# Score mask written into PSUM by ScalarE, GpSimd's scaling ahead of its centring, and a reordered opening, in a LayerNorm, per-token attention and ternary FFN layer on eight cores

## The chip, the cores and the metric

The kernel runs on the 8 cores of one Trainium2 chip. Each core takes 2048 of the 16384 tokens and all the weights; the cores exchange nothing. The metric is the device time in microseconds of the slowest core. Three runs of the kernel before gave 1245.57 (median), 1242.75 and 1245.89.

Engines are named as in the profile: PE is TensorE (PEld its weight loads), DVE is VectorE, ACT is ScalarE, POOL is GpSimd, SP is SyncE, which here only issues DMAs.

## The reference

```
xn = (x - mean(x)) / sqrt(var(x) + 1e-5)            # over the 2048 features
q, k, v = xn @ wq.T, xn @ wk.T, xn @ wv.T           # 16 heads of 128
# rope on q and k: position by position the same rotation
scores  = einsum('bshd,bstd->bsht', q, k) / sqrt(128)   # heads of ONE token against each other: 16 x 16
attn    = softmax(scores) @ v                       # per token
w_scale = max(mean(|wf|), 1e-6);  wfq = clip(round(wf / w_scale), -1, 1)
a_scale = max(|xn|);              xq  = clip(round(xn * 127 / a_scale), -127, 127)
out = x + attn @ wo.T + (xq @ wfq.T) * w_scale * a_scale / 127
```

q and k of one token get the same rotation, which leaves their scores unchanged, so the kernel leaves it out.

## The kernel before

A core's 2048 tokens are two halves h = 0, 1 of 1024. Each half goes through projections SQ, SK, SV (q, k, v), SO (the output projection) and SF (the ternary FFN), in the order (0,SQ) (0,SK) (0,SV) (1,SQ) (1,SK) (1,SV) (0,SO) (0,SF) (1,SO) (1,SF). A stage is 32 groups `n`: 16 blocks of 128 output features (`ob`) by 2 blocks of 512 tokens (`t`). A group is sixteen 128x128 by 128x512 matmuls into one of four banks `mm` (`project`, L427), which VectorE or ScalarE evicts. Five weight buffers W are filled by GpSimd's DMAs (`w_load`, L846) as the groups that used them end.

Attention of a half is 32 batches of 32 tokens. It runs inside another stage: that of half 0 in (1,SQ), that of half 1 in (0,SO). A batch's scores are 128x512 (four groups of 8 tokens, 16 heads each, against the same 8 tokens and 16 heads); all pairs of different tokens are masked with -1e30. Two banks `sc` hold scores. In slot s (group s of the stage) TensorE does, in this order: `scores` of batch s+2, `turn` of batch s (transposes of weights and values, L466 and L469), `mix` of batch s-1 (L479), then `project`. The first two batches' scores, exponentials and scalings are done in the last block of the SV stage before.

`scores` opens the bank with a full-width matmul of the identity and the mask (L446, start=True), then adds four 128x128 products (L450). There are 64 such mask matmuls.

In slot s VectorE does the row maxima of batch s+2 (L620), copies the turned batch s out of PSUM (L636), waits for the exponentials of batch s+2 and takes the reciprocal of their sums (L629). In (1,SQ) it then reduces or quantises a piece of wf (L570; L593, L596) and evicts every second group (L609). In (0,SO) it does `o_out(s-1)` (L673, PSUM plus SBUF) and `quantise_tile(s-1)`: a multiply of two SBUF operands (L648), the rounding (L651) and the clamp (L653), in a single buffer `tb[0]` in half 0.

ScalarE does the exponentials of batch s+2 (L793, four with a sum each), the copy of the mixed batch s-1 (L802) and, in (1,SQ), the eviction of every second group.

GpSimd does in (0,SO), in the written order: `centre_residual(0,s)` (L874), which waits for VectorE's `quantise_tile(s-1)` since the buffer is single; `norm(s+2)`, the scaling of the exponentials (L860), which waits for the reciprocal; every second slot a weight load.

The opening (0 to 53 us) loads x in tiles of 128 tokens on SP's queue, one after the other. Per tile VectorE does the moments (L517, L522) and, inside the next tile's moments behind their first piece, `shift` (L527); ScalarE does `deviation` (L736, L739) and `normalise` (L747); TensorE transposes (L399), VectorE and ScalarE each copy half of them out (`turned_tokens`: L532, L752). The first projection needs four tiles. The five first weight loads all wait for tile 2 (L884 in the source of before).

Of the kernel before, what the change touches and what calls it, by code (L numbers as in the profile page):

```python
# [102 lines left out]
def build_nc():  # L103
# [23 lines left out]
    def sem(name):  # L127
        return st.enter_context(nc.semaphore(name))
# [89 lines left out]
    a_xf = [sem(f"a_xf{i}") for i in range(2)]  # L218
    a_xt = sem("a_xt")
    a_ev = sem("a_ev")  # L220
    a_exp = sem("a_exp")
    a_av = sem("a_av")
    g_norm = sem("g_norm")
# [167 lines left out]
    def tensor_prog(e):  # L391
# [39 lines left out]
        def scores(h, b):  # L431
            n = h * NBATCH + b
            if b == 0:
                for g in range(4):
                    k = INDEX[h, SK, NOB - 1, 1] - g
                    e.wait_ge(evictor(k), EVICTED[k])
                    k = INDEX[h, SQ, NOB - 1, 1] - g
                    e.wait_ge(evictor(k), EVICTED[k])
                if h == 0:
                    e.wait_ge(d_mask, 16)  # L440

                    e.wait_ge(v_xt, 8)
                    e.wait_ge(a_xt, 8)
            if n >= 2:
                e.wait_ge(a_exp, n - 1)
            e.matmul(sc[b % 2][:], ident[:], maskn[:], start=True, stop=False,  # L446
                     skip_group_check=True)
            for j in range(4):
                g = b * 4 + j
                m = e.matmul(sc[b % 2][:, j * 128:(j + 1) * 128],  # L450
                             QA[h][:, g * 128:(g + 1) * 128],
                             KV3[:, b, 0, j * 128:(j + 1) * 128],
                             start=False, stop=True, skip_group_check=True)
            m.then_inc(p_sc, 1)
# [58 lines left out]
    def vector_prog(e):  # L513
        def moments(a):
            e.wait_ge(d_x[a % 8], 16 * (a // 8 + 1))
            for c in range(4):
                e.bn_stats(stats[:, a % 4, c * 6:(c + 1) * 6],  # L517
                           xsub(a)[:, c * 512:(c + 1) * 512]).then_inc(v_st, 1)
                if c == 0 and 2 <= a < 8:
                    shift(a - 1)  # L520
            e.wait_ge(v_st, 5 * a + 4)
            e.bn_aggr(mv[:, a, :], stats[:, a % 4, :]).then_inc(v_st, 1)  # L522
# [154 lines left out]
        for a in range(10):  # L677
            if a < 8:
                moments(a)
            if a == 0 or a == 7:  # L680
                shift(a)
            if a >= 2:
                turned_tokens(a - 2)
            if a == 6:
                evict(1)
            if a == 8:
                evict(3)
# [45 lines left out]
    def scalar_prog(e):  # L733
# [32 lines left out]
        def evict(n):  # L766
# [10 lines left out]
            else:  # L777
                e.activation(qk_out(h, stg_, ob, t), bank_view(n, stg_), AF.Copy  # L778
                             ).then_inc(a_ev, 1)

        def exponent(h, b):
            n = h * NBATCH + b
            e.wait_ge(v_mx, n + 1)
            if n == 0:

                e.wait_ge(v_xn, 32)
                e.wait_ge(v_wa, 10)
            if n >= 3:
                e.wait_ge(p_tr, n - 2)
            if n >= 4:  # L790
                e.wait_ge(v_rs, n - 3)
            for j in range(4):
                m = e.activation(Abuf[b % 3][:, j * 128:(j + 1) * 128],  # L793
                                 sc[b % 2][:, j * 128:(j + 1) * 128], AF.Exp,
                                 bias=nmax[:, n % 4, j:j + 1],
                                 accum_out=sums[:, n % 4, j:j + 1])
            m.then_inc(a_exp, 1)
# [9 lines left out]
        e.preload_act_table_set("natural_log_exp_and_others")  # L807
        e.wait_ge(g_init, 2)
        for a in range(9):
            if a < 8:  # L810
                deviation(a)
                normalise(a)
            if a >= 1:
                turned_tokens(a - 1)
            if a == 4:
                evict(0)
            if a == 6:
                evict(2)
            if a == 8:
                evict(4)  # L820
        normalise_fp32(0)
        for n, (h, stg_, ob, t) in enumerate(GROUPS):
# [4 lines left out]
                normalise_fp32(MOM_AT[n])  # L827
            if stg_ == SV and ob == NOB - 1:
                exponent(h, t)
            if (h, stg_) in ATT_STAGE:  # L830
                ah, s = ATT_STAGE[h, stg_], 2 * ob + t
                if s + 2 < NBATCH:
                    exponent(ah, s + 2)
                if s >= 1:
                    mixed(ah, s - 1)
            if ON_ACT[n] and n not in (0, 2, 4):
                evict(n)
            if (h, stg_) in ATT_STAGE and ob == NOB - 1 and t == 1:
# [2 lines left out]
    def gpsimd_prog(e):  # L841
# [39 lines left out]

        e.memset(epsc[:], EPS).then_inc(g_init, 1)
        e.memset(ones, 1.0).then_inc(g_init, 1)
        e.wait_ge(d_x[2], 16)  # L884
        for u in range(NW):
            w_load(u)
        for n, (h, stg_, ob, t) in enumerate(GROUPS):
            if n in XN_AT:
                centre_tile(XN_AT[n])
            if stg_ == SV and ob == NOB - 1:  # L890
                norm(h, t)
            if stg_ == SO:
                centre_residual(h, 2 * ob + t)
            if (h, stg_) in ATT_STAGE:
                s = 2 * ob + t
                if s + 2 < NBATCH:
                    norm(ATT_STAGE[h, stg_], s + 2)
            if stg_ == SF:
                s = 2 * ob + t
                if s >= 1:  # L900
                    add_y(h, s - 1)
                if s == NBATCH - 1:
                    add_y(h, s)
# [53 lines left out]
```

## Time and profile before

| what | value |
|---|---|
| median of three runs | 1245.57 us |
| profiled execution | 1245.03 us, span 1243.2 us on core 2, the slowest |
| spans of cores 0 to 7 | 1238.1, 1242.2, 1243.2, 1240.6, 1238.9, 1243.0, 1240.7, 1242.1 us |
| granted TensorE clock | 0.998 to 1.000 on all cores |
| PE busy | 1190.3 us, 96% of the span |
| DVE busy | 567.9 us, 46% |
| POOL busy | 352.8 us, 28% |
| ACT busy | 255.1 us, 21% |
| HBM read and written | 230.85 MB and 25.20 MB, 206 GB/s |

Times in the rows are from the start of core 2's span unless a group says otherwise. A matmul's row shows longer than its pace (a 128x512 matmul shows 0.38 us, one follows the other after 0.216), since they are pipelined. A few matmul records are missing. The bracket at the end of a row of the timeline is the idle time of the engine ahead of it and what ended it. The 1.8 us between span and time lie outside the span.

### The profile page before, as it was taken

What the parts mean: (1) busy time and instruction counts of PE and PEld (TensorE: products, weight loads), DVE (VectorE), ACT (ScalarE), POOL (GpSimd) and SP (SyncE); (2) the same over time, 40 slices, a digit from 0 to 9 for tenths busy, and PEclk for the clock granted to TensorE, in tenths of its full rate; (3) what the DMA queues carried; (4) which work ended last, traced back from release to release, by engine and by line L of the source; (5) the groups of instructions that cost most, each with busy time, mean ns of one, the idle gap of its engine ahead of it and who ended that gap; (6) DMA issues with size and microseconds to landing.
All of it is one profiled execution on the core that took longest, in us unless ns stands there. A gap on an engine that the chain in (4) does not pass through costs nothing.

```text
span 1243.2 us, 18439 instructions; the slowest of 8 cores (1238.1 to 1243.2 us)
## 1 busy us (share of the span) xinstructions
PE 1190.3 (96%) x6232; PEld 575.2 (46%) x6338; DVE 567.9 (46%) x857; ACT 255.1 (21%) x748; POOL 352.8 (28%) x358
## 2 busy tenths in 40 slices
PE   2999999999999999999999999999999999999998
PEld 2444444444445555444444445555444444444443
DVE  6368312222436665643434216677632218984221
ACT  5555300000014545300000014433300000000000
POOL 1010012322323233111111114544433334543333
PEclk9999999999999999999999999999999999999999
DMA  9499555557987876899989754445354579643442
GB/s 266 95 226 242 104 108 114 124 115 171 189 167 176 161 176 132 177 224 180 203 174 199 154 101 103 103 103 119 102 158 144 159 147 241 127 136 119 146 159 76
DMA packets 64122, 190.14 MB, mean 153 GB/s; under 512 B 7584, under 2 KB 7712, under 8 KB 61984
## 3 DMA queue, kind: packets, MB, share of 16 engines
q0 software_dynamic: 18432, 67.12, 34.2%
q1 hardware_dynamic: 45600, 121.85, 31.8%
q8 instruction: 53, 0.87, 0.3%
q14 instruction: 37, 0.30, 0.1%
HBM read 230.85 MB, written 25.20 MB: 206 GB/s over the span
## 4 chain that ended last, share of the span: by engine, by line
PE 79%; issue 6%; DVE 5%; DMA 5%; POOL 3%; ACT 1%; SPq 0%; DVEq 0%; POOLq 0%; ACTq 0%
PE mm L427 76%; POOL G L860 2%; DMA KV<-x 2%; DVE G L648 2%; DMA BA<-wf 1%; DVE G L651 1%; DVE R L653 1%; DMA G<-xr 1%; POOL G L874 1%; DMA KV<-xr 1%; ACT G L793 1%; PE tr L466 0%; DMA G<-wf 0%; PE sc L450 0%; PE av L479 0%
## 5 line engine op out<-in xcount | busy, mean ns | idle before, releaser
L427 PE MATMUL mm<-R,W 128*128 128x512 bf16 x5029 | 1112.5, 380 | 13.5 <-ACT R L752 5.3
L427 PEld LDWEIGHTS mm<-R,W 128*128 128x128 bf16 x5120 | 498.0, 98 | 597.9 <-issue 13.8
L612 DVE CAST KV<-mm 128x512 bf16<-128x512 f32 x64 | 44.3, 691 | 254.7 <-PE mm L427 254.7
L665 DVE SCALAR_TENSOR_TENSOR G<-mm,wsc,S 128x512 f32<-128x512 f32 x64 | 48.1, 751 | 169.6 <-PE mm L427 169.3
L793 ACT ACTIVATE G<-sc,nmax 128x128 bf16<-128x128 f32 x256 | 90.7, 366 | 163.2 <-DVE nmax L620 152.8
L778 ACT ACTIVATE KV<-mm 128x512 bf16<-128x512 f32 x64 | 38.2, 597 | 385.2 <-PE mm L427 385.2
L874 POOL TENSOR_TENSOR G<-KV,BA 128x512 f32<-128x512 f32 x60 | 77.5, 1292 | 122.7 <-DVE R L653 109.5
L880 POOL TENSOR_TENSOR KV<-KV,G 128x512 f32<-128x512 f32 x60 | 75.9, 1266 | 120.0 <-DVE G L665 119.9
L860 POOL TENSOR_TENSOR G<-G,rsum 128x512 bf16<-128x512 bf16 x64 | 67.6, 1056 | 103.7 <-DVE rsum L629 103.7
L846 POOL DMA_DIRECT2D W<-wv x32 | 24.3, 759 | 169.7 <-PE mm L427 169.7
L846 POOL DMA_DIRECT2D W<-wk x32 | 22.0, 687 | 166.5 <-PE mm L427 166.5
L648 DVE TENSOR_TENSOR G<-G,BB 128x512 f32<-128x512 f32 x64 | 63.6, 993 | 0.0
L846 POOL DMA_DIRECT2D W<-wq x32 | 18.0, 565 | 132.5 <-PE mm L427 118.8
L793 ACT ACTIVATION_READ_ACCUMULATOR G<-sc,nmax 128x1 f32 x256 | 52.0, 203 | 0.0
L620 DVE TENSOR_REDUCE nmax<-sc 128x4 f32<-128x512 f32 x64 | 43.8, 685 | 10.4 <-PE sc L450 9.7
L629 DVE RECIPROCAL rsum<-sums 128x4 f32<-128x4 f32 x64 | 11.4, 178 | 80.9 <-ACT G L793 47.5
L563 DVE TENSOR_TENSOR R<-G,BB 128x512 bf16<-128x512 f32 x32 | 24.6, 776 | 49.4 <-POOL G L853 49.4
L517 DVE BATCH_NORM_STATS2 stats<-KV 128x6 f32<-128x512 f32 x64 | 40.0, 681 | 12.8 <-DMA KV<-x 12.8
L673 DVE TENSOR_TENSOR KV<-mm,KV 128x512 f32<-128x512 f32 x60 | 41.3, 689 | 6.8 <-POOL G L874 3.4
L636 DVE COPY G<-tr 128x1024 bf16<-128x1024 bf16 x64 | 43.6, 680 | 0.4 <-PE tr L469 0.4
L853 POOL TENSOR_TENSOR G<-G,BA 128x512 f32<-128x512 f32 x32 | 41.1, 1288 | 3.4 <-DMA G<-xr 2.9
L802 ACT ACTIVATE R<-av 128x512 bf16<-128x512 f32 x64 | 38.9, 608 | 13.7 <-PE av L479 13.7
(62 smaller groups left out, 570.7 us busy)
## 6 DMA issues: line engine op xcount, KB each, us to landing
G<-wf SPq DMA_DIRECT2D x37, 512.0 KB, 7.2
KV<-x SPq DMA_DIRECT2D x16, 1024.0 KB, 11.5
W<-wq POOLq DMA_DIRECT2D x32, 512.0 KB, 9.7
W<-wk POOLq DMA_DIRECT2D x32, 512.0 KB, 7.8
W<-wv POOLq DMA_DIRECT2D x32, 512.0 KB, 7.8
W<-wo POOLq DMA_DIRECT2D x32, 512.0 KB, 6.3
W<-wfq SPq DMA_DIRECT2D x32, 512.0 KB, 3.6
KV<-xr SPq DMA_DIRECT2D x60, 256.0 KB, 4.9
```

The costliest lines, as they stand in the source:

```text
L427: m = e.matmul(mm[n % 4][:], W[u % NW][:, c * 128:(c + 1) * 128], mov, start=(c == 0), stop=(c == KC - 1))
L612: e.tensor_copy(qk_out(h, stg_, ob, t), bank_view(n, stg_)).then_inc(v_ev, 1)
L620: e.tensor_reduce(nmax[:, n % 4, :], sc[b % 2][:].rearrange("p (j c) -> p j c", c=128), axis=AX.X, op=ALU.max, negate=True).then_inc(v_mx, 1)
L636: e.tensor_copy(ATV[b % 2], tr[:]).then_inc(v_tr, 1)
L648: e.tensor_tensor(buf, buf, BB[:, t * 512:(t + 1) * 512], ALU.mult).then_inc(v_dq, 1)
L665: e.scalar_tensor_tensor(tb[s % 2], mm[n % 4][:], wsc[:, 0:1], S[:, (s % 2) * 512:(s % 2 + 1) * 512], ALU.mult, ALU.mult).then_inc(v_ev, 1)
L673: e.tensor_tensor(y_tile(s), mm[n % 4][:], y_tile(s), ALU.add).then_inc(v_ev, 1)
L793: m = e.activation(Abuf[b % 3][:, j * 128:(j + 1) * 128], sc[b % 2][:, j * 128:(j + 1) * 128], AF.Exp, bias=nmax[:, n % 4, j:j + 1], accum ...
L846: e.dma_start(out=W[u % NW][:], in_=w_in[stg_][u % NOB]).then_inc(d_w[u % NW], 16)
L860: e.tensor_tensor(A, A, rsum[:, n % 4, :].unsqueeze(2).to_broadcast([128, 4, 128]), ALU.mult).then_inc(g_norm, 1)
L874: e.tensor_tensor(tb[s % 2 if h else 0], y_tile(s), BA[:, (s % 2) * 512:(s % 2 + 1) * 512], ALU.add).then_inc(g_d, 1)
L880: e.tensor_tensor(y_tile(s), y_tile(s), tb[s % 2], ALU.add).then_inc(g_y, 1)
```

## The change

Three things are changed.

The mask. Only batches 0 and 1 still open their bank with the mask matmul. For every batch n from 2 on, ScalarE copies the mask from SBUF into the bank (`mask_bank`), once the exponentials of batch n-2 have read it; TensorE waits for that copy and not for the exponentials, and adds the four products to it. ScalarE does the copy of batch s+4 in slot s, behind the exponentials of s+2 and the copy of s-1.

GpSimd. In the stages with an attention, `norm(s+2)` is written ahead of `centre_residual(s)`. That bears on (0,SO) alone; (1,SQ) has no centring and (1,SO) no attention.

The opening. VectorE and ScalarE copy out the fourth block's transposes (a = 3) ahead of the fifth block's moments and normalising, and the shift of block 3 comes ahead of tile 4. The five first weight loads wait for tiles 1, 3, 4, 5 and 6, one each, and no longer all for tile 2.

```diff
--- before.py
+++ after.py
@@ -218,6 +218,7 @@
     a_xf = [sem(f"a_xf{i}") for i in range(2)]
     a_xt = sem("a_xt")
     a_ev = sem("a_ev")
+    a_mk = sem("a_mk")
     a_exp = sem("a_exp")
     a_av = sem("a_av")
     g_norm = sem("g_norm")
@@ -436,15 +437,17 @@
                     e.wait_ge(evictor(k), EVICTED[k])
                     k = INDEX[h, SQ, NOB - 1, 1] - g
                     e.wait_ge(evictor(k), EVICTED[k])
-                if h == 0:
-                    e.wait_ge(d_mask, 16)
-
-                    e.wait_ge(v_xt, 8)
-                    e.wait_ge(a_xt, 8)
-            if n >= 2:
-                e.wait_ge(a_exp, n - 1)
-            e.matmul(sc[b % 2][:], ident[:], maskn[:], start=True, stop=False,
-                     skip_group_check=True)
+            if n == 0:
+                e.wait_ge(d_mask, 16)
+
+                e.wait_ge(v_xt, 8)
+                e.wait_ge(a_xt, 8)
+            if n < 2:
+
+                e.matmul(sc[n][:], ident[:], maskn[:], start=True, stop=False,
+                         skip_group_check=True)
+            else:
+                e.wait_ge(a_mk, n - 1)
             for j in range(4):
                 g = b * 4 + j
                 m = e.matmul(sc[b % 2][:, j * 128:(j + 1) * 128],
@@ -516,7 +519,7 @@
             for c in range(4):
                 e.bn_stats(stats[:, a % 4, c * 6:(c + 1) * 6],
                            xsub(a)[:, c * 512:(c + 1) * 512]).then_inc(v_st, 1)
-                if c == 0 and 2 <= a < 8:
+                if c == 0 and 2 <= a < 8 and a != 4:
                     shift(a - 1)
             e.wait_ge(v_st, 5 * a + 4)
             e.bn_aggr(mv[:, a, :], stats[:, a % 4, :]).then_inc(v_st, 1)
@@ -677,9 +680,15 @@
         for a in range(10):
             if a < 8:
                 moments(a)
-            if a == 0 or a == 7:
+            if a == 3:
+                turned_tokens(1)
+            if a in (0, 3, 7):
                 shift(a)
-            if a >= 2:
+            if a == 3:
+
+                turned_tokens(2)
+                turned_tokens(3)
+            elif a == 2 or a >= 6:
                 turned_tokens(a - 2)
             if a == 6:
                 evict(1)
@@ -778,6 +787,11 @@
                 e.activation(qk_out(h, stg_, ob, t), bank_view(n, stg_), AF.Copy
                              ).then_inc(a_ev, 1)
 
+        def mask_bank(n):
+
+            e.wait_ge(a_exp, n - 1)
+            e.activation(sc[n % 2][:], maskn[:], AF.Copy).then_inc(a_mk, 1)
+
         def exponent(h, b):
             n = h * NBATCH + b
             e.wait_ge(v_mx, n + 1)
@@ -807,10 +821,12 @@
         e.preload_act_table_set("natural_log_exp_and_others")
         e.wait_ge(g_init, 2)
         for a in range(9):
+            if a == 4:
+                turned_tokens(3)
             if a < 8:
                 deviation(a)
                 normalise(a)
-            if a >= 1:
+            if a >= 1 and a != 4:
                 turned_tokens(a - 1)
             if a == 4:
                 evict(0)
@@ -827,12 +843,15 @@
                 normalise_fp32(MOM_AT[n])
             if stg_ == SV and ob == NOB - 1:
                 exponent(h, t)
+                mask_bank(h * NBATCH + t + 2)
             if (h, stg_) in ATT_STAGE:
                 ah, s = ATT_STAGE[h, stg_], 2 * ob + t
                 if s + 2 < NBATCH:
                     exponent(ah, s + 2)
                 if s >= 1:
                     mixed(ah, s - 1)
+                if s + 2 < NBATCH and ah * NBATCH + s + 4 < 2 * NBATCH:
+                    mask_bank(ah * NBATCH + s + 4)
             if ON_ACT[n] and n not in (0, 2, 4):
                 evict(n)
             if (h, stg_) in ATT_STAGE and ob == NOB - 1 and t == 1:
@@ -881,20 +900,20 @@
 
         e.memset(epsc[:], EPS).then_inc(g_init, 1)
         e.memset(ones, 1.0).then_inc(g_init, 1)
-        e.wait_ge(d_x[2], 16)
         for u in range(NW):
+            e.wait_ge(d_x[(1, 3, 4, 5, 6)[u]], 16)
             w_load(u)
         for n, (h, stg_, ob, t) in enumerate(GROUPS):
             if n in XN_AT:
                 centre_tile(XN_AT[n])
             if stg_ == SV and ob == NOB - 1:
                 norm(h, t)
-            if stg_ == SO:
-                centre_residual(h, 2 * ob + t)
             if (h, stg_) in ATT_STAGE:
                 s = 2 * ob + t
                 if s + 2 < NBATCH:
                     norm(ATT_STAGE[h, stg_], s + 2)
+            if stg_ == SO:
+                centre_residual(h, 2 * ob + t)
             if stg_ == SF:
                 s = 2 * ob + t
                 if s >= 1:
```

## Rows read from the trace of the kernel before

**Rows 1.** timeline of PE in stage (1,SQ): start us, us, engine line, names [idle <-releaser]

```profile
404.08 0.38 PE L446 MATMUL sc<-maskn,ident_s 128*128 128x512 bf16 x1
404.30 0.39 PE L450 MATMUL sc<-KV,R 128*128 128x128 bf16 x4
408.64 0.38 PE L446 MATMUL sc<-maskn,ident_s 128*128 128x512 bf16 x1
```

**Rows 2.** timeline of DVE in (0,SO): first and last row maximum, and one slot

```profile
750.10 0.69 DVE L620 TENSOR_REDUCE nmax<-sc 128x4 f32<-128x512 f32 x1 [2.21 <-PE sc L450]
...
802.94 0.18 DVE L629 RECIPROCAL rsum<-sums 128x4 f32<-128x4 f32 x1 [1.28 <-ACT G L793]
...
803.72 0.68 DVE L648 TENSOR_TENSOR G<-G,BB 128x512 f32<-128x512 f32 x1
...
805.38 0.68 DVE L620 TENSOR_REDUCE nmax<-sc 128x4 f32<-128x512 f32 x1
...
890.72 0.68 DVE L620 TENSOR_REDUCE nmax<-sc 128x4 f32<-128x512 f32 x1
```

**Rows 3.** timeline of POOL and PE in the same slot of (0,SO)

```profile
805.61 1.26 POOL L874 TENSOR_TENSOR G<-KV,BA 128x512 f32<-128x512 f32 x1 [2.92 <-DVE R L653]
...
806.83 1.04 POOL L860 TENSOR_TENSOR G<-G,rsum 128x512 bf16<-128x512 bf16 x1
...
808.13 0.38 PE L466 MATMUL tr<-ident_s,G 128*128 128x128 bf16 x4 [0.44 <-POOL G L860]
```

**Rows 4.** timeline, (1,SQ) and slot 0 of (0,SO): waits on a load and on DVE

```profile
455.68 1.22 DVE L570 TENSOR_REDUCE S<-BA 128x1 f32<-128x1024 f32 x1 [2.45 <-DMA BA<-wf]
...
517.98 0.38 PE L466 MATMUL tr<-ident_s,G 128*128 128x128 bf16 x4 [1.51 <-DVE G L636]
...
745.42 0.38 PE L466 MATMUL tr<-ident_s,G 128*128 128x128 bf16 x4 [0.61 <-DVE KV L612]
```

**Rows 5.** groups of instructions: line, names and shapes, xcount, busy us, mean ns, idle before

```profile
L778 ACT ACTIVATE KV<-mm 128x512 bf16<-128x512 f32 x64 | 38.2, 597 | 385.2 <-PE mm L427 385.2
```

**Rows 6.** timeline: POOL's scaling after the reciprocal; L648 beside POOL, twice

```profile
477.14 0.18 DVE L629 RECIPROCAL rsum<-sums 128x4 f32<-128x4 f32 x1 [1.64 <-ACT G L793]
...
477.48 1.03 POOL L860 TENSOR_TENSOR G<-G,rsum 128x512 bf16<-128x512 bf16 x1 [2.90 <-DVE rsum L629]
...
897.18 1.04 POOL L860 TENSOR_TENSOR G<-G,rsum 128x512 bf16<-128x512 bf16 x1
...
897.93 0.83 DVE L648 TENSOR_TENSOR G<-G,BB 128x512 f32<-128x512 f32 x1
...
1035.69 1.27 POOL L874 TENSOR_TENSOR G<-KV,BA 128x512 f32<-128x512 f32 x1 [1.76 <-DVE R L653]
1036.06 1.44 DVE L648 TENSOR_TENSOR G<-G,BB 128x512 f32<-128x512 f32 x1
```

**Rows 7.** timeline of the opening, all engines

```profile
11.31 2.47 DVE L517 BATCH_NORM_STATS2 stats<-KV 128x6 f32<-128x512 f32 x4 [0.81 <-DMA KV<-x]
...
14.93 2.81 POOL L846 DMA_DIRECT2D W<-wq  x5 [13.63 <-DMA KV<-x]
...
25.75 1.87 PE L399 MATMUL sc<-ident_s,G 128*128 128x128 bf16 x16 [2.15 <-ACT G L747]
...
28.41 0.69 DVE L517 BATCH_NORM_STATS2 stats<-KV 128x6 f32<-128x512 f32 x1 [2.17 <-DMA KV<-x]
...
32.89 6.18 PE L427 MATMUL mm<-R,W 128*128 128x512 bf16 x15 [5.27 <-ACT R L752]
...
44.14 0.68 DVE L517 BATCH_NORM_STATS2 stats<-KV 128x6 f32<-128x512 f32 x1
...
52.22 1.06 PE L399 MATMUL sc<-ident_s,G 128*128 128x128 bf16 x16
```

**Rows 8.** DMA queues from 40 to 42 us: kind, packets, MB, share of 16 engines

```profile
q1 hardware_dynamic: 56, 0.06, 13.0%
```

**Rows 9.** timeline of PE on core 5: the same transposes as 52.22

```profile
51.20 1.06 PE L399 MATMUL sc<-ident_s,G 128*128 128x128 bf16 x16
```

## The prediction, made before the changed kernel was run

> **What bounds the kernel now.** I read the page first: TensorE is busy 96% of the span (the table above), so an instruction taken off TensorE is worth its pace wherever nothing else is late. Then the timeline by stage, to find where something else is late. A slot is one group of sixteen projection matmuls with the attention work attached to it.
>
> In stage (1,SQ) the mask matmul starts 0.22 us before the first score matmul, a slot is 4.56 us long, and TensorE shows no idle time in it [rows 1]: TensorE bounds this stage. In stage (0,SO) it does not. The row maxima of slots 1 and 29 start at 750.10 and 890.72, 28 slots apart, so a slot is 5.02 us [rows 2]. VectorE sets that. From row maximum to row maximum (800.37 to 805.38) it runs the maximum and the copy of the turned weights, waits 1.28 us for ScalarE's exponentials of the very batch whose maximum it just took, then runs the reciprocal at 802.94, o_out, the multiply L648 at 803.72, L651, L653, and goes straight to the next maximum at 805.38, for which the scores were done long before. Nothing in this loop waits for TensorE or GpSimd. TensorE's wait for GpSimd's scaling, 0.44 us at 808.13 [rows 3], is what a faster engine shows when the loop beside it is slower: the reader is to see that the releaser named there is not what bounds the stage.
>
> **The change, part by part.** The sum is made against the profiled execution, 1245.03 us, which lies 0.54 us under the median of 1245.57.
>
> *The mask matmuls.* 62 of 64 go, each worth 0.216 us (a slot is 4.56 us for 16 projection matmuls, 16 quarter-width ones that cost about four more, and this one: 21 at one pace). All 62 would be 13.4 us. Those of slots 0 of both attention stages save nothing, since the next thing is a transpose that waits for VectorE's cast of the last V unit, 0.61 us at 745.42 [rows 4]. In (1,SQ), slots 1 to 25 save their 25. Slots 26 to 29 do not: there the quantisation of wf makes VectorE the late one, and TensorE waits for it 1.51 us at 517.98 [rows 4]. Then two in stage (1,SV) and the one of slot 1 of (0,SO), ahead of the maximum at 750.10, which waited for scores [rows 2]. All later ones lie beside VectorE's own 5.02 us loop and save nothing. Sum: 28 x 0.216 = **6.0 us saved**; bounds 0.6 (if (1,SQ) keeps its pace, a rival below) and 13.4.
>
> *The mask copies.* 62 copies of 128x512 into a bank go onto ScalarE. No row shows such a copy; the nearest is its eviction of 128x512 at 597 ns [rows 5]. I bound it between that half again and that twice over, 0.3 to 1.2 us, and take 0.6. In (1,SQ) ScalarE then does the exponentials (about 1.4 us, by VectorE's 1.28 of waiting for them [rows 2]), one av copy, one eviction in every second slot and one mask copy, three times 0.6: 3.2 us of a 4.34 us slot. The copy stands behind the exponentials and the av copy, so it delays only the eviction, whose bank is wanted again four slots later, and TensorE asks for the bank two slots later. Hidden, cost 0; it would begin to cost from a copy of about 1.7 us on.
>
> *GpSimd's order in (0,SO).* Before, the scaling of batch s+2 is queued behind centring tile s, which waits for VectorE's L653 (805.61, 2.92 us idle); so it runs at 806.83 to 807.87 and falls into VectorE's 1.28 us wait for the exponentials [rows 3]. After, it waits for the reciprocal alone. In (1,SQ), where it has nothing ahead of it, it starts 0.34 us after the reciprocal and takes 1.03: it ends 1.37 us after the reciprocal's start [rows 6]. L648 starts 0.78 us after the reciprocal and takes 0.68 [rows 2], so the two now overlap by 0.59 us. Both read only from SBUF, and the rows say what that does: beside the same scaling L648 took 0.83 in place of 0.68 and ended at 898.76, 0.54 after it; beside the centring it took 1.44 and ended at 1037.50, again 0.54 after it [rows 6]. So L648 will end 0.54 us after the scaling: 1.37 + 0.54 = 1.91 after the reciprocal, in place of 0.78 + 0.68 = 1.46. That is 0.45 us in a loop with no slack, in the 29 slots 1 to 29: 13.2 us. Slot 30 gives back the 0.15 it pays now. **13.0 us lost**; bounds 0 and 29 x 0.76 = 22 (the whole extension beside the centring). TensorE's own wait of 0.44 goes, but its next ones (the turned weights from VectorE, the av copy from ScalarE) follow VectorE's loop, so nothing comes back. Centring keeps its place behind L653, and the weight loads queued behind it on GpSimd wait for a projection that ended long before.
>
> The Trainium skill, "SBUF — State Buffer", section "SBUF: two separate sides", speaks against this part: VectorE with two SBUF inputs and a GpSimd operation that reads SBUF take one port pair as an exclusive lock for the whole instruction, whoever starts first, and the other blocks entirely. Taken literally, L648 would do its full 0.68 after the scaling: as an estimate 0.59 us a slot, 17 us in all, and 1254.8 in place of my sum. The trace agrees that it blocks, but with 0.54 after the end.
>
> *The opening.* Now the fourth block's copy on ScalarE stands behind normalising the fifth, which waits for VectorE at a tile that lands at 28.41; the first projection starts at 32.89, though the transposes were done at 27.62. After, ScalarE's copy runs at 27.7 to 28.7 and the projection starts near 29.2: 3.7 us earlier [rows 7]. Next late is x. The first weight load is issued when tile 1 has landed (11.31) and not tile 2 (14.93) [rows 7], so it takes its half of the DMA engines up to 3.6 us longer, and the last tile, whose traffic has ended by 40 us (13% left, the mask) [rows 8], lands up to 1.8 us later, near 42.1. From that tile's statistics (44.14) to the last transposes (52.22) the chain VectorE, ScalarE, TensorE takes 8.1 us [rows 7]: 50.2 after, 2.0 saved on core 2. Core 5, whose span is only 0.2 shorter, has its last transposes at 51.20 [rows 9] and saves 1.0. The slowest core so saves **1.2 us**; bounds -1 (last weight lands late) and 3.7.
>
> Sum: 1245.03 - 6.0 + 13.0 - 1.2 = **1250.8 us**. With the softer terms (savings 5 to 9, loss 12 to 14) this case alone spans 1248 to 1254.
>
> **The rivals.**
>
> *The overlap costs nothing* (the scaling and L648 interleave, or the scaling slips past it). Then 1245.03 - 7.2 = 1237.8 us. It decides from 7.2 / 29 = 0.25 us a slot: below that the kernel is faster. For it: only one row shows this scaling beside L648, at its tail. Against it: the two rows of different GpSimd work give the same 0.54, and the row of 1.44 is one of 20 of 1.44 to 1.46 among the 32 of stage (1,SO). Chance 0.13.
>
> *TensorE's wait for GpSimd is the bound of (0,SO)*, as its rows suggest. Then its slots fall to 4.34 us, 30 x 0.67 = 20 us more: 1218 us. Against it: VectorE's loop closes without TensorE. Chance 0.03.
>
> *Loads bound (1,SQ)*. Each half unit of wf must arrive within two slots, which shrink from 9.12 to 8.69 us; VectorE already waited 2.45 us for one at 455.68 [rows 4]. If the stage keeps 4.56 us a slot, 25 x 0.216 = 5.4 us come back: 1256.2 us. Against it: of the 22 reads of wf in this stage only three waited on this core, this one longest, and TensorE has the slack of a queued slot between such a wait and its own. Chance 0.08.
>
> **How the numbers follow.** My forecast has 0.76. A measurement can tell about 0.3% from no change: the bounds are 1241.8 and 1249.3. Of the 0.76, 0.61 lies over 1249.3 and 0.15 under it, where the opening or the masks give more than I take. Slower: 0.61 + 0.08 = 0.69. Same: 0.15. Faster: 0.13 + 0.03 = 0.16. The likeliest case's own range is 1248 to 1254. To leave out no more than 0.2 the range takes in the rival without a loss: 1237 to 1256.
>
> **What would show it.** In (0,SO), L648 at about 1.13 us in place of 0.68, ending 0.54 after GpSimd's scaling, and 5.47 us from maximum to maximum; GpSimd's scaling 0.3 us behind the reciprocal; no idle of TensorE under GpSimd's name there, but under VectorE's or ScalarE's. In (1,SQ), slots of 4.34 us. In the opening, the first projection near 29.2 and the last transposes near 50.2. I am wrong if L648 stays at 0.68, or if slots in (0,SO) stay at 5.02.

## The result, and the profile after

| | before | after |
|---|---|---|
| median (lowest to highest) of 4 runs each | 1245.09 us (1242.75 to 1245.89) | 1252.59 us (1252.09 to 1253.93) |
| profiled execution | 1245.03 us | 1253.93 us |
| its slowest core | core 2, 1243.2 us | core 6, 1252.4 us |
| PE busy | 1190.3 us, 96% | 1188.0 us, 95% |
| DVE busy | 567.9 us | 581.1 us |
| ACT busy | 255.1 us | 285.8 us |

The changed kernel is slower: the ratio of the times is 1.0065, with a 95% interval of 1.0048 to 1.0082. The forecast was 1250.8 us. In some executions one of the chip's two dies runs at a lower granted clock (0.96 to 0.97 on average) and takes some per cent longer, so such executions are left out below, or the four cores of the other die are compared.

Six marks, read off the timelines, cut the two profiled executions into stretches. Each row gives the length on the slowest core of each, and then the difference that I had predicted.

| stretch | before, core 2 | after, core 6 | difference | predicted |
|---|---|---|---|---|
| start to the last transposes of x | 52.22 | 53.04 | +0.8 | -1.2 |
| to slot 0 of (1,SQ) | 320.59 | 320.59 | 0.0 | 0 |
| slot 0 to slot 31 of (1,SQ) | 145.17 | 139.82 | -5.4 | -5.4 |
| to the row maximum of slot 1 of (0,SO) | 232.12 | 233.16 | +1.0 | -0.6 |
| to that of slot 29 | 140.62 | 153.17 | +12.6 | +12.6 |
| to the end | 352.48 | 352.62 | +0.1 | +0.3 |

The sum is +9.2 us of span, and +5.7 by the predicted column. The profiled execution is 1.3 us over the median of its kernel; the medians differ by 7.5 us. The table compares two different cores; on average over all eight the five differences that are not zero are +0.9, -6.3, -0.9, +12.6 and +0.8, together +7.2 us.

**The stage (0,SO)**, first. The timeline of the changed kernel on core 6, for one slot (start us, us, engine line, names, idle ahead and releaser), with the rows that answer to [rows 2] and [rows 3]. The lines have moved by three for VectorE (L629 is L632, L648 is L651, L651 is L654, L653 is L656, L620 is L623, L673 is L676), and L860 is L879.

```profile
803.94 0.18 DVE L632 RECIPROCAL rsum<-sums 128x4 f32<-128x4 f32 x1 [1.28 <-ACT G L807]
804.11 0.69 DVE L676 TENSOR_TENSOR KV<-mm,KV 128x512 f32<-128x512 f32 x1
804.12 0.62 ACT L793 ACTIVATE sc<-maskn 128x512 f32<-128x512 bf16 x1
804.26 1.04 POOL L879 TENSOR_TENSOR G<-G,rsum 128x512 bf16<-128x512 bf16 x1 [1.58 <-DVE rsum L632]
...
804.40 0.38 PE L482 MATMUL av<-G 128*128 128x128 bf16 x4 [0.99 <-ACT R L816]
...
804.72 1.13 DVE L651 TENSOR_TENSOR G<-G,BB 128x512 f32<-128x512 f32 x1
...
806.83 0.68 DVE L623 TENSOR_REDUCE nmax<-sc 128x4 f32<-128x512 f32 x1
```

The scaling starts 0.32 us behind the reciprocal and ends at 805.30. The multiply (now L651) starts beside it, takes 1.13 us in place of 0.68, and ends at 805.85, 0.55 after it. The o_out ahead of it, with one operand from PSUM, keeps its 0.69 us beside the same scaling. The maximum before this slot started at 801.37, so the slot is 5.46 us where it was 5.02; between the maxima of slots 1 and 29 it is 5.47 on average.

The groups of instructions of the changed kernel (count, busy us, mean ns, idle ahead) give the multiply and the mask copy as sums.

```profile
L651 DVE TENSOR_TENSOR G<-G,BB 128x512 f32<-128x512 f32 x64 | 78.0, 1219 | 0.0
L793 ACT ACTIVATE sc<-maskn 128x512 f32<-128x512 bf16 x62 | 38.4, 620 | 0.5
```

The multiply's group was 63.6 us before (993 ns each), so 14.4 us came in, while VectorE's busy time as a whole grew by 13.2. The mask copy is 620 ns each, and nothing waits for it.

TensorE's waits in the changed kernel (us in all, times, longest) show who is named in place of GpSimd.

```profile
PE av L482 <- ACT R L816: 26.7, 29, 1.0
PE mm L428 <- DVE R L656: 2.3, 1, 2.3
PE tr L469 <- DVE G L639: 2.2, 1, 2.2
```

The 25 waits for GpSimd's scaling are gone, and for ScalarE's copy of the mixed batch there are 29 waits where there were 3. That copy stands behind the exponentials, which wait for the row maximum: the name differs, the bound is VectorE's loop both times.

**The stage (1,SQ).** The timeline of TensorE, two slots in a row, where [rows 1] stood:

```profile
403.60 0.39 PE L453 MATMUL sc<-KV,R 128*128 128x128 bf16 x4
...
407.95 0.39 PE L453 MATMUL sc<-KV,R 128*128 128x128 bf16 x4
```

A slot opens with the score products and is 4.35 us long, 0.21 less than before. Near the end of the stage core 6 loses some of it again. This is its timeline on VectorE and TensorE:

```profile
509.96 0.75 DVE L596 TENSOR_SCALAR BB<-BA,wsc 128x1024 bf16<-128x1024 f32 x1 [2.82 <-DMA BA<-wf]
...
513.45 0.38 PE L469 MATMUL tr<-ident_s,G 128*128 128x128 bf16 x4 [2.18 <-DVE G L639]
...
514.11 5.30 PE L428 MATMUL mm<-R,W 128*128 128x512 bf16 x16
```

VectorE waits 2.82 us for a piece of wf. The turned batch is queued behind that on VectorE, so TensorE waits 2.18 us. Its next sixteen projection matmuls then take 5.30 us where they take 3.6 elsewhere. The windows view of the same core (busy time of PE, PEld, DVE, ACT and POOL, granted clock, DMA share, GB/s) says why:

```profile
505.00:513.00 8.00, 5.28 (x33) 2.38 (x30) 3.80 (x7) 3.68 (x12) 1.57 (x2) 1.00 0.84 192
513.00:516.00 3.00, 2.56 (x18) 1.49 (x19) 2.84 (x4) 0.60 (x1) 0.00 (x0) 0.75 0.97 292
516.00:519.00 3.00, 3.00 (x11) 1.10 (x10) 0.68 (x1) 0.00 (x0) 0.00 (x0) 0.68 0.76 171
519.00:522.00 3.00, 3.00 (x18) 1.50 (x17) 1.95 (x3) 0.60 (x1) 0.53 (x1) 1.00 0.78 128
```

Behind the idle time the granted clock is 0.75 and 0.68 of full for six microseconds: for part of them TensorE ran at its lower level, 1.2 in place of 2.4 GHz. On core 6 this makes the fourth stretch 233.2 us long, 1.0 us more than before. On the seven other cores it is 231.5. Core 7 waits at the same place for 1.20 us and keeps a granted clock of 1.00.

The change did not bring this wait. In the kernel before, VectorE waits for the same piece of wf on all eight cores, 1.71 to 3.08 us, and TensorE behind it for 1.07 to 2.40 us. These are the longest ones (core 5, timeline of VectorE and TensorE):

```profile
513.55 0.75 DVE L593 TENSOR_SCALAR BB<-BA,wsc 128x1024 bf16<-128x1024 f32 x1 [3.08 <-DMA BA<-wf]
...
517.04 0.38 PE L466 MATMUL tr<-ident_s,G 128*128 128x128 bf16 x4 [2.40 <-DVE G L636]
...
517.71 5.30 PE L427 MATMUL mm<-R,W 128*128 128x512 bf16 x16
```

There too a group takes 5.30 us, and the granted clock is 0.66 from 517 to 522 us. Before, the fourth stretch is 233.8 us on cores 1 and 5, which lost clock so, and 232.1 on the six others. In the changed kernel the wait of TensorE is 0 to 2.18 us.

**The opening.** The timeline of the changed kernel, core 6:

```profile
29.69 5.34 PE L428 MATMUL mm<-R,W 128*128 128x512 bf16 x16 [1.26 <-ACT R L761]
...
43.83 0.69 DVE L520 BATCH_NORM_STATS2 stats<-KV 128x6 f32<-128x512 f32 x1 [3.12 <-DMA KV<-x]
...
47.24 1.01 PE L400 MATMUL tr<-ident_s,G 128*128 128x128 bf16 x8 [2.71 <-ACT G L756]
...
48.90 4.30 PE L428 MATMUL mm<-R,W 128*128 128x512 bf16 x16
53.04 1.06 PE L400 MATMUL sc<-ident_s,G 128*128 128x128 bf16 x16
```

The projection starts 3.2 us earlier than in [rows 7], but VectorE waits 3.12 us for the last tile of x, TensorE runs dry for 2.71 us, and then works slower. The windows of the same core:

```profile
44.60:47.20 2.60, 0.00 (x0) 0.00 (x0) 2.09 (x5) 2.41 (x2) 0.00 (x0) 0.94 0.08 17
47.20:49.00 1.80, 1.76 (x17) 1.79 (x18) 0.07 (x1) 1.46 (x4) 0.00 (x0) 0.50 0.00 0
49.00:52.90 3.90, 3.90 (x17) 1.64 (x16) 1.33 (x3) 3.00 (x2) 0.00 (x0) 0.83 0.00 0
```

The clock is at 0.50 behind the idle time, which is the lower level throughout. Cores 0 and 2 show the same (granted clock 0.83 from 44 to 54 us, with a wait of 2.37 us on core 0), the other five 1.00. One of these five is core 4, whose wait is as long as core 0's:

```profile
47.09 0.61 PE L400 MATMUL tr<-ident_s,G 128*128 128x128 bf16 x8 [2.37 <-ACT G L756]
...
51.60 1.05 PE L400 MATMUL sc<-ident_s,G 128*128 128x128 bf16 x16
```

From the last tile's statistics to the last transposes it takes 7.9 us on the five cores at full clock and 9.2 to 9.4 on cores 0, 2 and 6. So the lower clock costs 1.3 to 1.5 us here, and whether it comes is not decided by the length of this wait alone.

### The profile page after: what moved, and what is told of

Its sections match the earlier page's. It is cut to its first block, busy times and chain, and to the rows that moved or that the text cites. A ratio compares the mean times of both kernels' runs of the same rounds, so it can differ in the third digit from the quotient of the medians.

```text
span 1252.4 us, 18549 instructions; the slowest of 8 cores (1244.7 to 1252.4 us)
## 1 busy us (share of the span) xinstructions
PE 1188.0 (95%) x6276; PEld 571.1 (46%) x6276; DVE 581.1 (46%) x857; ACT 285.8 (23%) x810; POOL 351.4 (28%) x358
## 4 chain that ended last, share of the span: by engine, by line
PE 79%; DVE 7%; DMA 4%; ACT 4%; issue 4%; DVEq 0%; SPq 0%; POOL 0%; ACTq 0%; POOLq 0%
PE mm L428 77%; ACT G L807 4%; DMA KV<-x 3%; DVE G L651 3%; DVE nmax L623 2%; DVE G L654 1%; DMA G<-xr 1%; PE tr L469 1%; PE sc L453 1%; DMA G<-wf 1%; PE tr L472 1%; PE av L482 1%; POOL G L893 0%; SPq L268 0%; DVE R L656 0%
## 5 line engine op out<-in xcount | busy, mean ns | idle before, releaser
L879 POOL TENSOR_TENSOR G<-G,rsum 128x512 bf16<-128x512 bf16 x64 | 67.5, 1054 | 136.9 <-DVE rsum L632 133.9
L651 DVE TENSOR_TENSOR G<-G,BB 128x512 f32<-128x512 f32 x64 | 78.0, 1219 | 0.0
L482 PE MATMUL av<-G 128*128 128x128 bf16 x256 | 24.6, 218 | 27.1 <-ACT R L816 26.7
L632 DVE RECIPROCAL rsum<-sums 128x4 f32<-128x4 f32 x64 | 11.4, 178 | 81.9 <-ACT G L807 81.9
L623 DVE TENSOR_REDUCE nmax<-sc 128x4 f32<-128x512 f32 x64 | 43.8, 684 | 5.7 <-PE sc L453 4.5
L676 DVE TENSOR_TENSOR KV<-mm,KV 128x512 f32<-128x512 f32 x60 | 41.3, 689 | 7.0 <-POOL G L893 4.6
L816 ACT ACTIVATE R<-av 128x512 bf16<-128x512 f32 x64 | 38.8, 606 | 14.6 <-PE av L482 14.4
```

The source lines that it names most:

```text
L623: e.tensor_reduce(nmax[:, n % 4, :], sc[b % 2][:].rearrange("p (j c) -> p j c", c=128), axis=AX.X, op=ALU.max, negate=True).then_inc(v_mx, 1)
L651: e.tensor_tensor(buf, buf, BB[:, t * 512:(t + 1) * 512], ALU.mult).then_inc(v_dq, 1)
L676: e.tensor_tensor(y_tile(s), mm[n % 4][:], y_tile(s), ALU.add).then_inc(v_ev, 1)
L879: e.tensor_tensor(A, A, rsum[:, n % 4, :].unsqueeze(2).to_broadcast([128, 4, 128]), ALU.mult).then_inc(g_norm, 1)
```

## The experiments

**The four parts by themselves.** The first four kernels put the change together anew: everything but GpSimd's order, GpSimd's order alone, the mask alone, the opening alone (turns and loads). What is compared is the slowest of cores 0 to 3, with a median of 1243.3 us for the kernel before (five executions).

The edit of the first, against the changed kernel (the second is its reverse, against the kernel before):

```diff
+            if stg_ == SO:
+                centre_residual(h, 2 * ob + t)
             if (h, stg_) in ATT_STAGE:
                 s = 2 * ob + t
                 if s + 2 < NBATCH:
                     norm(ATT_STAGE[h, stg_], s + 2)
-            if stg_ == SO:
-                centre_residual(h, 2 * ob + t)
```

> The changed kernel with GpSimd's old order (centring ahead of the scaling) in (0,SO). Theory V (VectorE's loop bounds (0,SO), and L648 with its two SBUF operands is blocked by the scaling beside it): L648 back at 0.68 us, 5.02 us from row maximum to row maximum, 13 us less than the changed kernel, 1239.6 us. Rival S (ScalarE's mask copies lengthen (0,SO), since TensorE waits for ScalarE's av copy in the changed kernel): the period stays at 5.46 us, 1252.6 us. Rival G (GpSimd's order gives TensorE something, and the loss is elsewhere): slower than the changed kernel, 1257 us or more.

> The kernel before with GpSimd's new order alone (scaling ahead of centring), mask matmuls kept. Theory V: L648 at 1.13 us, period 5.46 us, 13 us more than before, 1258 us. Rival S: the period stays at 5.02 us, 1245 us. Rival G (TensorE's wait for GpSimd's scaling was the bound of (0,SO)): slots of 4.56 us, 14 us less, 1231 us.

The third and fourth need no diff of their own: they are the hunks of the change's diff on a_mk, the mask matmul and `mask_bank`, and those on the opening and the first five loads.

> The kernel before with the mask copies alone. Theory V: 28 of 62 mask matmuls were on the path; slots of (1,SQ) at 4.34 us, (0,SO) at 5.02 us as before; 6 to 7 us less than before, 1238.5 us. Rival (all 62 count): 13.4 us less, 1231.7 us. Rival S: (0,SO) slower than 5.02 us, no gain or a loss.

> The kernel before with the new opening alone (order of copies and the five weight loads). First projection near 29.3 to 30.7 us in place of 31.9 to 32.9. Theory X (the earlier weight loads make the last x tile land later, TensorE idles ahead of the transposes that need it and its granted clock falls): last transposes at 51 to 54 us, the slowest core 0 to 2 us longer than before, 1245 to 1247 us. Rival (the earlier start is kept): 3 us less, 1242 us.

| kernel | slowest of cores 0 to 3, median | difference of the means, 95% | slot of (0,SO) | (1,SQ), slot 0 to 31 | last transposes |
|---|---|---|---|---|---|
| before | 1243.3 | | 5.02 | 144.6 | 51.1 |
| all but the order | 1238.9 | -4.4 (-6.7 to -2.1) | 5.02 | 137.6 | 52.4 |
| order alone | 1257.5 | +14.0 (+12.6 to +15.4) | 5.48 | 144.9 | 50.8 |
| mask alone | 1238.3 | -4.7 (-6.8 to -2.5) | 5.02 | 139.4 | 51.1 |
| opening alone | 1242.8 | +0.5 (-1.1 to +2.2) | 5.02 | 144.6 | 51.4 |

(The three stretches are means over cores 0 to 3 of one profiled execution each, from the timelines.)

The order alone carries the loss. The kernel with it shows the same rows without a mask copy anywhere (timeline of VectorE and GpSimd, core 1):

```profile
800.43 0.18 DVE L629 RECIPROCAL rsum<-sums 128x4 f32<-128x4 f32 x1 [1.29 <-ACT G L793]
...
800.77 1.03 POOL L860 TENSOR_TENSOR G<-G,rsum 128x512 bf16<-128x512 bf16 x1 [0.87 <-DVE rsum L629]
801.21 1.14 DVE L648 TENSOR_TENSOR G<-G,BB 128x512 f32<-128x512 f32 x1
```

The multiply ends at 802.35, again 0.55 behind the scaling. The mask alone gives 5.2 us in (1,SQ) and 4.7 in all, less than the 6 to 7 that I expected of it, though the interval takes in 6. The opening as a whole is worth nothing that these runs can tell.

**What of the scaling blocks the multiply?** Three kernels replace GpSimd's scaling of batches 2 to 31 of half 1. One scales only half of the columns; one fills the weights with a constant; one does four fills, so that the last still runs when the multiply starts. They so leave out half or all of the scaling of these batches. The edits, in this order:

```diff
+            if h == 1 and b >= 2:
+                e.tensor_tensor(A[:, 0:2, :], A[:, 0:2, :],
+                                rsum[:, n % 4, 0:2].unsqueeze(2).to_broadcast([128, 2, 128]),
+                                ALU.mult).then_inc(g_norm, 1)
+                return
...
+            if h == 1 and b >= 2:
+                e.memset(Abuf[b % 3], 0.0625).then_inc(g_norm, 1)
+                return
...
+            if h == 1 and b >= 2:
+                e.wait_ge(g_norm, n)
+                e.memset(stats[:], 0.0625)
+                e.memset(colsT[:], 0.0625)
+                e.memset(mv[:], 0.0625)
+                e.memset(Abuf[b % 3], 0.0625).then_inc(g_norm, 1)
+                return
```

> The changed kernel, with GpSimd scaling only the first half of the columns of each batch from 2 on in half 1 (the other half is left unscaled, so the output is not the reference's). Theory V with the port (L648 ends 0.54 us after a scaling that still runs when it starts): the scaling ends about 0.85 us after the reciprocal's start, L648 starts at 0.78 and ends by 1.46 as when alone, 0.68 to 0.75 us long; period 5.02 us, 12 to 13 us less than the changed kernel. Rival (what costs is that the scaling starts there at all, or its place in the queue, not how long it lies beside L648): L648 stays at 1.13 us, period 5.46 us.

> The changed kernel, with GpSimd filling each batch's weights from 2 on in half 1 with a constant (a memset of the same 128x512 bf16, which reads nothing) in place of scaling them, so the output is not the reference's. Theory V with the port as reads (both sides read SBUF): L648 at 0.68 us beside the fill, period 5.02 us. Rival (any GpSimd operation beside it blocks L648, by its write or by being there): L648 ends 0.54 us after the fill's end, over 0.68 us if the fill takes over 0.4 us.

Half the scaling: 1239.21 us, ratio 0.9951 (0.9934 to 0.9968) to the kernel before. Its timeline, core 4:

```profile
802.61 0.60 POOL L880 TENSOR_TENSOR G<-G,rsum 128x256 bf16<-128x256 bf16 x1 [0.86 <-DVE rsum L632]
803.05 0.71 DVE L651 TENSOR_TENSOR G<-G,BB 128x512 f32<-128x512 f32 x1
```

The scaling ends at 803.21, the multiply at 803.76, 0.55 later. By its own length it would have ended at 803.73. So it pays 0.03 us, though it started beside the scaling as before: the price goes by where the scaling ends, and is no fixed one for having met it. The slot is 5.05 us.

One fill: 1238.88 us, ratio 0.995 (0.9932 to 0.9968). This run cannot tell. The fill is so short that it is over before the multiply could suffer (timeline, core 6):

```profile
801.36 0.52 POOL L880 MEMSET G<- 128x512 bf16 x1 [0.85 <-DVE rsum L632]
801.83 0.68 DVE L651 TENSOR_TENSOR G<-G,BB 128x512 f32<-128x512 f32 x1
```

By the 0.55 the multiply would end at 802.43 and it ends at 802.51 by its own length, so either reading fits. The kernel with four fills was made for that.

> The changed kernel, in half 1 from batch 2 on GpSimd fills three small idle tiles and then the batch's weights with constants and does not scale (the output is not the reference's). None of these fills reads a tensor; together they should run from about 0.3 to 1.25 us after the reciprocal's start and so lie under L648's start at 0.78 as the scaling does. In e8 the fill ended before it could tell. Theory V with the port as reads: L648 at 0.68 us, period 5.02 us. Rival (any GpSimd operation beside it blocks L648): L648 at 0.9 to 1.1 us, ending 0.54 us after the last fill; period 5.25 to 5.45 us.

It took 1240.31 us, ratio 0.9944 (0.9928 to 0.9961). Timeline, core 7:

```profile
802.77 0.52 POOL L884 MEMSET G<- 128x512 bf16 x1
802.92 0.68 DVE L651 TENSOR_TENSOR G<-G,BB 128x512 f32<-128x512 f32 x1
```

The fill ends at 803.29; by the 0.55 the multiply would end at 803.84. It ends at 803.60, with its full speed. GpSimd being busy, and writing the buffer that the scaling writes, costs the multiply nothing. The scaling and the centring, which do block it, both read SBUF tensors, and the fills read none. A fill differs from them in its kind too, and no run has a GpSimd operation of another kind that reads, so that it is the reading is the likely account and not a separate finding.

**The opening, in two.** The fourth kernel found no gain in the opening. Its two halves were run, each alone against the kernel before. The first takes the change's hunks on `shift` and `turned_tokens`, on VectorE and ScalarE, and leaves the loads; of these hunks ScalarE's is shown first. The second takes the hunk on the loads alone.

```diff
+            if a == 4:
+                turned_tokens(3)
...
-        e.wait_ge(d_x[2], 16)
         for u in range(NW):
+            e.wait_ge(d_x[(1, 3, 4, 5, 6)[u]], 16)
             w_load(u)
```

> The kernel before with the new order of VectorE's and ScalarE's copies in the opening, and the five weight loads where they were (all behind x tile 2). Theory X (the earlier weight loads take the DMA engines' share from x): first projection at 29.3 to 30.7 us if the first weight is there (it landed at 27 us), the last x tile as before, last transposes at 48.5 to 50 us, the cores 1.5 to 2.5 us shorter than before. Rival (the chain through the last tiles sets the end whatever the loads do): last transposes at 50 to 52 us, no gain.

> The kernel before with the weight loads moved (one each behind x tiles 1, 3, 4, 5, 6), the copies in the old order. Theory X: x tiles 3 to 7 land 1 to 3 us later, the first projection starts later than before (33 to 35 us), last transposes at 52 to 54 us, the cores 1 to 2 us longer than before. Rival: the loads have no part in it, nothing changes by over 0.5 us.

| kernel | time | ratio, 95% | first projection | last transposes |
|---|---|---|---|---|
| before | 1245.88 | | 32.4 | 51.1 |
| copies' order alone | 1243.95 | 0.9987 (0.9977 to 0.9996) | 29.8 | 49.0 |
| loads alone | 1248.14 | 1.0017 (1.0002 to 1.0032) | 35.2 | 54.2 |

(First projection and last transposes are means over the eight cores, from the timelines.)

The copies' order is the useful half: 2.6 us earlier in the projection, 2.1 at the last transposes. Moving the loads costs 3.1 there. In the whole time they are worth less, 0.13% gained and 0.17% lost, with intervals that end close to nothing. In the kernel with the loads alone VectorE waits for x three times (timeline, core 6):

```profile
24.27 0.69 DVE L517 BATCH_NORM_STATS2 stats<-KV 128x6 f32<-128x512 f32 x1 [1.70 <-DMA KV<-x]
...
30.90 0.69 DVE L517 BATCH_NORM_STATS2 stats<-KV 128x6 f32<-128x512 f32 x1 [2.73 <-DMA KV<-x]
...
37.05 0.69 DVE L517 BATCH_NORM_STATS2 stats<-KV 128x6 f32<-128x512 f32 x1 [2.64 <-DMA KV<-x]
```

In the profile before, the last two of these pieces ran on the same core at 28.12 (after a wait of 1.00) and 34.71 (3.08): the tiles land 2.3 us and more later now. The DMA queues between 16 and 20 us (packets, MB, share of 16 engines; q1 is SP's, q0 the weight loads') show what takes their place. Before, on core 6:

```profile
q1 hardware_dynamic: 181, 1.31, 100.2%
```

With the loads moved, on core 6:

```profile
q1 hardware_dynamic: 119, 0.87, 61.8%
q0 software_dynamic: 60, 0.25, 41.5%
```

The first weight load is issued at 12.37 and not at 15.83, and x gets 0.44 MB less in these four microseconds. Nothing gives that back later: from 20 to 36 us x has about half of the engines in both kernels (51.8% and 51.1%).

**A version that beats both.** VectorE's loop in (0,SO) has 1.28 us in which it waits for the exponentials of the batch whose maximum it has just taken. The reciprocal is all that needs them. Moved to the end of VectorE's slot, it waits for nothing, with the mask copies kept and GpSimd in the old order. The edit, with the mask hunks of the change:

```diff
                 turned(ah, s)
-                if s + 2 < NBATCH:
+                if s + 2 < NBATCH and stg_ == SQ:
                     row_scale(ah, s + 2)
...
                     quantise_tile(h, s - 1)
+                if h == 0 and s + 2 < NBATCH:
+                    row_scale(1, s + 2)
```

> The kernel before with the mask copies, and in (0,SO) VectorE's reciprocal of batch s+2 moved behind quantise_tile(s-1), so that the wait for ScalarE's exponentials has other work in it; GpSimd's old order. Theory V (VectorE's loop of 5.02 us, 1.28 us of it idle, bounds the stage): the loop shortens to about 3.8 us, TensorE bounds (0,SO) at 4.34 us a slot, L648 at 0.68 us since the scaling falls beside the next row maximum and copies; 19 us less than with the mask copies alone, 1219 to 1222 us. Rival (TensorE's wait for GpSimd's scaling bounds the stage, and the scaling now comes later): the period stays at 5.0 us or more, 1238 us or slower.

It took 1219.17 us (1217.61 to 1219.82), ratio 0.9786 (0.9766 to 0.9806). Timeline, core 2:

```profile
803.64 0.17 DVE L632 RECIPROCAL rsum<-sums 128x4 f32<-128x4 f32 x1
803.88 1.25 POOL L887 TENSOR_TENSOR G<-KV,BA 128x512 f32<-128x512 f32 x1 [1.56 <-DVE rsum L632]
803.96 0.39 PE L453 MATMUL sc<-KV,R 128*128 128x128 bf16 x4
...
804.52 0.69 DVE L623 TENSOR_REDUCE nmax<-sc 128x4 f32<-128x512 f32 x1 [0.71 <-PE sc L453]
...
805.11 1.03 POOL L873 TENSOR_TENSOR G<-G,rsum 128x512 bf16<-128x512 bf16 x1
...
806.33 0.68 DVE L651 TENSOR_TENSOR G<-G,BB 128x512 f32<-128x512 f32 x1
...
808.31 0.39 PE L453 MATMUL sc<-KV,R 128*128 128x128 bf16 x4
```

A slot is 4.35 us, TensorE's own pace as in (1,SQ), and now VectorE waits for TensorE's scores. The scaling ends at 806.14, ahead of the multiply, which keeps its 0.68. The mask copies should pay in this stage too now, since TensorE bounds it; no run has the late reciprocal with the mask matmuls in place, so their share is not shown.

> The same with GpSimd's new order (scaling ahead of centring). The scaling waits for the late reciprocal, so centring starts about 1.3 us later, and o_out and L648 of the next slot wait for it or lie beside it. Theory V: period 4.34 to 4.9 us, L648 beside the centring only if that is late; 1220 to 1235 us, not faster than the old order. Rival (the new order is a gain wherever VectorE has slack): faster than the old order.

The same kernel with the scaling ahead of the centring took 1238.61 us, ratio 0.9945 (0.9925 to 0.9965), 19.4 us more. Here the order costs through another door (timeline, core 2):

```profile
804.10 0.69 DVE L676 TENSOR_TENSOR KV<-mm,KV 128x512 f32<-128x512 f32 x1 [1.34 <-POOL G L887]
```

VectorE's o_out waits for the centred tile, which now stands behind the scaling. A slot is 4.91 us, which is 15.9 us over 28 slots; the stretch behind the last row maximum is 3.1 us longer on average too, and why is not shown.

> The late reciprocal with the mask copies and GpSimd's old order (1219 us), plus the new order of copies in the opening with the weight loads where they were. Theory X: the opening saves its 1.5 to 2.5 us on top, 1217 us. Rival: no gain over 1219 us.

Adding the copies' order to the first of the two gave 1219.53 us (1216.93 to 1221.59), ratio 0.9785 (0.9763 to 0.9807), the same as without. The last transposes did come earlier, at 49.8 on average against 51.4, but the time did not follow, and my expectation missed. The profiled executions show where it went in part. At the last row maximum of (0,SO) the lead is still there (861.8 us on average against 863.3). Of it 0.9 us is lost on average behind that, where the rest of the kernel takes 351.8 in place of 351.0, which stays open. The slowest core, 5, also has 140.3 us from slot 0 to slot 31 of (1,SQ), where the average is 138.2, since TensorE waits 1.93 us behind a late piece of wf.

## Why the prediction was right, and where it was not

**TensorE bounds (1,SQ), VectorE (0,SO).** Shown. The mask matmuls gave 0.21 us a slot in the first and nothing in the second: with them gone and the order as before the slot of (0,SO) stayed at 5.02 us. The late reciprocal closes the argument from the other side: it changes VectorE's order alone, and the slot falls to TensorE's 4.35.

**The mask matmuls, 6.0 us.** The slot shrank by 0.21 us, as summed. That the table has the very 5.4 us of 25 x 0.216 is luck, since it sets core 2 of before against core 6 of after: core against core the stretch gave 4.4 (core 6) to 7.6 us (core 2), 6.3 on average. The spread is the wait of TensorE at 517.98 [rows 4]. I put it down to VectorE's quantisation and took it as fixed. But VectorE itself waited 2.15 us for a piece of wf ahead of it, at 514.49 on core 2, a fourth late read where the prediction counts three, and the wait comes and goes with the arrival of wf. The 0.6 us for the three masks behind the stage came on every core that kept its clock (232.1 us before, 231.5 after), and was lost on core 6 to the lower clock. The part alone gave 4.7 us, with 6.0 inside its interval.

**The mask copies, hidden.** 620 ns each where I took 0.6 us, and no wait carries their name.

**The order, 13.0 us.** This step held in each part: the scaling 0.32 us behind the reciprocal, the multiply at 1.13, its end 0.55 after the scaling, slots of 5.47, 12.6 us over 28 slots, and 14.0 us for this part alone. (The prediction writes 13.2 us for 29 slots of 0.45, which are 13.05.) Of the Trainium skill, "SBUF — State Buffer", "SBUF: two separate sides", the trace bears out two things. The first is which operations conflict: a multiply of two SBUF operands is held up by GpSimd operations that read SBUF and not by the four fills, which only write, and o_out, with one operand from PSUM, keeps 0.69 us. The second is that the price goes by the end of the other operation (half a scaling). It differs in one: blocked for its whole length, the multiply would end 0.68 us after the scaling, but in the 29 blocked slots of core 6, as in those of core 0, it ends 0.54 to 0.56 after it.

**The opening, -1.2 us.** This is the step that failed, in size and in sign: +0.8 us between the slowest cores, +0.9 on average over all eight. Its first half was right (the projection starts at 29.7 on core 6, 29.2 predicted). What I summed wrongly is the next late thing. I let the last tile land near 42.1 us; it came at 43.8 on core 6 and at 44.6 on core 2, the core of the forecast. And from there I used the 8.1 us of before, a chain that ran beside a busy TensorE. At full clock it is still 7.9 us (five cores), but 9.2 to 9.4 on the three cores where TensorE had run dry and then worked at its lower clock. The two runs with one half each show the cause: moving the loads costs 3.1 us at the last transposes, where I had allowed at most 1.8 for them, and takes back all that the copies' order gives. The Trainium skill, "TensorE: Matmul & The Clock Gate", Part 1, warns that idle time costs TensorE its clock; the trace agrees on core 6, with 0.50 of full speed behind 2.71 us of idle, while core 4 kept 1.00 behind 2.37 us.

**The rival of the loads.** (1,SQ) as a whole kept its saving, so the rival as I put it fell. Single pieces of wf do come late, and one cost core 6 2.18 us of waiting and some 1.7 us of lower clock (5.30 in place of 3.61 for one group). But shorter slots are not the cause: before the change the same piece is late on all eight cores, by 1.71 to 3.08 us, and two of them lose clock. The forecast started from core 2, which did not, so my sum had no term for it.

**The sum.** Predicted were 5.8 us, measured 7.5 by the medians and 7.2 by the average of the eight cores. By that average the opening is 2.1 us worse than summed and the part behind slot 29 of (0,SO) 0.5 worse; slots 0 to 31 of (1,SQ) are 0.9 better and the stretch behind them 0.3. So the total is nearer than its worst term, since two misses in the other direction took 1.2 us of it away.

## What to carry to other kernels

Where two engines form a loop, find the operation in it that waits, ask what alone needs the waited-for result, and put that last: one instruction moved on VectorE, with the mask copies, was worth 25 us here; the mask copies alone gave 5, and the change, which has them with GpSimd's new order and the new opening, lost 7.5. Before moving a GpSimd operation that reads SBUF, look at which VectorE instructions with two SBUF operands it will then lie beside, and reckon that they end about 0.55 us after it. A stall of TensorE can cost its own length and a spell at the lower clock behind it: look for both.

## What the runs showed of the hardware

The end of the blocked multiply is 0.54 to 0.56 us after the end of the GpSimd operation, whether that is the scaling (1.04 us) or the centring (1.27, [rows 6]); alone it takes 0.68, so 0.13 us of it seem to be through before it is held. GpSimd's fills leave it quite alone. I had not expected stalls of TensorE that cost nearly twice their length: behind 2.18 us of waiting the granted clock was 0.75 and 0.68, behind 2.71 us it was 0.50, and behind 1.20 us on another core it stayed 1.00. The length of the wait does not settle it: behind 2.37 us core 0 fell to 0.68 (47 to 50 us) and core 4 stayed at 1.00. ScalarE's copy of 128x512 from SBUF bf16 into a PSUM bank takes 620 ns, its eviction out of one 597 [rows 5]. And with one weight load let go 3.5 us earlier, and the other four spread over the later tiles, the tiles of x landed 2.3 us and more later, though a load is 512 KB and a tile a megabyte.
